# Routing and quarter hand-over between two feed-forward layers, put in another order

**Profiler page.** One profiled execution on the slowest core, in us unless ns is written; L12 is line 12 of the kernel. 1 busy time (PEld: TensorE's weight loads), 2 busy tenths in 40 slices (PEclk: granted clock), 3 DMA queues, 4 the chain that ended last, 5 costly groups with the idle time before them and its releaser, 6 DMA issues.

```text
span 406.1 us, 6924 instructions
## 1 busy us (share of the span) xinstructions
PE 379.2 (93%) x2266; PEld 329.3 (81%) x2266; DVE 297.5 (73%) x604; ACT 223.0 (55%) x447; POOL 183.8 (45%) x207
## 2 busy tenths in 40 slices
PE   5798899999989898799999999999999999999996
PEld 5687789999889788678788878888788888888885
DVE  5689688798688866777677767676877667666674
ACT  4789976567756545554645454444454444444521
POOL 5988444513662113656444154554345344353420
PEclk9999999999999999899999999999999999999999
DMA  5911101110000000222221221222242352323101
GB/s 126 306 41 52 49 19 44 51 46 0 2 9 20 20 8 2 78 79 79 77 79 52 79 71 48 78 79 77 80 116 77 87 162 77 116 80 94 62 0 52
DMA packets 20786, 27.16 MB, mean 67 GB/s; under 512 B 10896, under 2 KB 13584, under 8 KB 20752
## 3 DMA queue, kind: packets, MB, share of 16 engines
q1 hardware_dynamic: 20480, 26.47, 22.5%
q10 hardware_dynamic: 272, 0.26, 0.2%
HBM read 24.36 MB, written 1.05 MB: 63 GB/s over the span
## 4 chain that ended last, share of the span: by engine, by line
PE 55%; DVE 4%; issue 2%; POOL 1%; ACT 1%; DVEq 0%; ACTq 0%; POOLq 0%
PE bank L1348 15%; PE bank L1350 15%; PE bank L1349 15%; PE bank L1245 2%; PE bank L1268 1%; PE bank L1226 1%; PE bank L1206 1%; PE bank L1472 1%; POOL wl L587 1%; PE bank L1437 1%; DVE t_t L1040 1%; DVE t_t L1033 1%; DVE h_t L1057 1%; PE bank L1300 0%; PE bank L1258 0%
## 5 line engine op out<-in xcount | busy, mean ns | idle before, releaser
L587 POOL TENSOR_TENSOR wl<-wraw,wh 128x768 fp32r<-128x768 f32 x48 | 88.8, 1851 | 102.3 <-DVE hl L1062 102.3
L1348 PE MATMUL bank<-xh,wh 128*128 128x512 f32 (+1 forms) x280 | 106.0, 379 | 2.5 <-DVE t_t L1033 2.3
L1350 PE MATMUL bank<-xh,wl 128*128 128x512 f32 (+1 forms) x280 | 100.3, 358 | 0.0
L1349 PE MATMUL bank<-xl,wh 128*128 128x512 f32 (+1 forms) x280 | 100.2, 358 | 0.0
L688 ACT ACTIVATE hh<-h_t 128x512 fp32r<-128x512 f32 (+1 forms) x72 | 40.3, 559 | 89.0 <-DVE h_t L1057 78.4
L1062 DVE TENSOR_TENSOR hl<-h_t,hh 128x512 fp32r<-128x512 f32 (+1 forms) x72 | 45.0, 625 | 24.7 <-ACT hh L688 24.5
L1348 PEld LDWEIGHTS bank<-xh,wh 128*128 128x128 f32 x280 | 53.1, 189 | 10.1 <-issue 2.8
L1033 DVE SCALAR_TENSOR_TENSOR t_t<-s_t,bank 128x512 f32<-128x512 f32 (+1 forms) x72 | 42.8, 595 | 24.9 <-ACT s_t L832 24.5
L1350 PEld LDWEIGHTS bank<-xh,wl 128*128 128x128 f32 x280 | 53.0, 189 | 8.1
L1349 PEld LDWEIGHTS bank<-xl,wh 128*128 128x128 f32 x280 | 53.2, 190 | 6.9
L1348 PE MATMUL bank<-hh,wh 128*128 128x512 f32 (+1 forms) x140 | 49.8, 356 | 1.9 <-DVE hl L1062 1.8
(11 more groups left out here) (121 smaller groups left out, 577.7 us busy)
## 6 DMA issues: line engine op xcount, KB each, us to landing
wraw<-w SPq DMA_DIRECT2D x54, 384.0 KB, 3.1
kbd<-khl SPq DMA_DIRECT2D x80, 8.0 KB
kbd<-khl SPq DMA_DIRECT2D x40, 16.0 KB
x<-x_in SPq DMA_DIRECT2D x2, 256.0 KB, 3.7
ctx_v<-ctx_in SPq DMA_DIRECT2D x2, 256.0 KB, 6.6
x<-x_in SPq DMA_DIRECT2D x1, 512.0 KB, 5.8
ot<-sel_in SPq DMA_DIRECT2D x1, 512.0 KB, 5.2
out<-x SPq DMA_DIRECT2D x4, 128.0 KB, 3.1
```

The source lines that it names most:

```text
L587: ops.tensor_tensor(wl[:, slot, :], src, wh[:, slot, :].bitcast(F32), ALU.subtract).then_inc(F.w_split, 1)
L1348: nc.tensor.matmul(o, wh[:, slot, w_sl], rh, start=first, stop=False, skip_group_check=reopened)
L1349: nc.tensor.matmul(o, wh[:, slot, w_sl], rl, start=False, stop=False, skip_group_check=reopened)
L1350: return nc.tensor.matmul(o, wl[:, slot, w_sl], rh, start=False, stop=stop, skip_group_check=reopened)
```

**Starting point.**

| | before |
|---|---|
| time, median of 3 runs | 408.66 us (408.49 to 410.19) |
| profiled execution: its time, its span | 408.22 us, 406.1 us |
| TensorE matmuls busy | 379.2 us (93%) |
| VectorE busy | 297.5 us (73%) |
| ScalarE busy | 223.0 us (55%) |
| GpSimd busy | 183.8 us (45%) |
| mean granted TensorE clock | 0.996 |

**Reference program.**

```python
x = x + tanh(g_xattn[0]) * attn0(layernorm(x), ctx)
x = x + tanh(g_ffn[0])   * ffn0(layernorm(x))            # silu(x@gate) * (x@up) @ down
x = x + tanh(g_xattn[1]) * attn1(layernorm(x), ctx)
...
router_logits = x @ gate_w.T
sel_w, sel_e = top_k(router_logits, 8);  sel_w = softmax(sel_w)
masked_w = zeros.at[rows, sel_e].set(sel_w)
g = einsum('th,eih->tei', x, w_gate_proj);  u = einsum('th,eih->tei', x, w_up_proj)
h = silu(g) * u * masked_w[:, :, None]
out = einsum('tei,ehi->th', h, w_down_proj)
x = x + tanh(g_ffn[1]) * out
```

**Patch.** In steps 22 to 26 (and for the second routing in steps 44 to 46) calls change place:

- VectorE: the routing's second half (`route_choose`: which logits are the 8 highest) leaves `route` in step 22 and goes behind the multiply of step 23. `route_low` goes behind the gate of its step. In step 25 `add_quarter` goes ahead of `split_h`.
- ScalarE: `route_high` goes behind the conversion of weights `w_high`. In step 24 the last quarter's `take_out` goes ahead of `round_h`.
- TensorE: `route_transposes` goes behind `up`; in step 24 `spread` goes behind `down`.

```diff
--- before.py
+++ after.py
@@ -887,8 +887,6 @@
                 gate(s)
                 if s - 1 in ROUTED:
                     route_exp(ROUTED.index(s - 1))
-                if s - 2 in ROUTED:
-                    route_high(ROUTED.index(s - 2))
                 if s in START:
                     tick1(START[s], 0)
                 for k, n in beside(s, 0):
@@ -896,10 +894,14 @@
                 m = s - MOE0 + PREP
                 if 0 <= m < 2 * MC:
                     w_high(F0 + m)
+                if s - 2 in ROUTED:
+                    route_high(ROUTED.index(s - 2))
+                if s == MOE0:
+                    take_out(QP - 1)
                 round_h(s)
                 if s == STEPS - ROWS:
                     take_out(QP + 1)
-                if s and first(s):
+                if s and first(s) and s != MOE0:
                     take_out(pass_of(s) - 1)
                 for k, n in beside(s, 1):
                     tick(k, n + 1)
@@ -1100,6 +1102,8 @@
                 routing.wait(done)
                 ops.tensor_tensor(ew[:], lg[:], top[:, :, 0:1].to_broadcast([P, HT, EXPERTS]), ALU.subtract
                                   ).then_inc(R.d_ready, 1)
+
+            def route_choose():
                 for t in range(HT):
                     done = routing.mark(ops.match_replace(rep[:, t, :], top[:, t, :], lg[:, t, :], NEG))
                 routing.wait(done)
@@ -1134,21 +1138,24 @@
             for n in range(ALONE + 1):
                 tick0(n)
             for s in range(STEPS):
+                if s == MOE0 + 1:
+                    add_quarter(BACK_AT[s])
                 if s:
                     split_h(s - 1)
-                if s - 2 in ROUTED:
-                    route_low(ROUTED.index(s - 2))
                 if s in START:
                     tick1(START[s], 0)
                 for k, n in beside(s, 0):
                     tick(k, n + 1)
-                if s in BACK_AT:
+                if s in BACK_AT and s != MOE0 + 1:
                     add_quarter(BACK_AT[s])
                 gate(s)
+                if s - 2 in ROUTED:
+                    route_low(ROUTED.index(s - 2))
                 if s >= MOE0:
                     weigh(s)
                 multiply(s)
                 if s - 1 in ROUTED:
+                    route_choose()
                     route_norm(ROUTED.index(s - 1))
                 for k, n in beside(s, 1):
                     tick(k, n + 1)
@@ -1492,8 +1499,6 @@
                     turn_over(WARM[n + 2])
             for s in range(STEPS):
                 gate(s)
-                if s - 2 in ROUTED:
-                    route_transposes(ROUTED.index(s - 2))
                 if s in START:
                     scores(A[1], START[s] * 2 * HT)
                 if s in BACK_AT:
@@ -1507,10 +1512,12 @@
                 if s > MOE0 and (s - MOE0) % CPQ == 0:
                     spread(s)
                 up(s)
+                if s - 2 in ROUTED:
+                    route_transposes(ROUTED.index(s - 2))
+                if s and s not in BACK_AT:
+                    down_rows(s - 1) if by_rows(s - 1) else down(s - 1)
                 if s == MOE0:
                     spread(s)
-                if s and s not in BACK_AT:
-                    down_rows(s - 1) if by_rows(s - 1) else down(s - 1)
                 for k, n in beside(s, 1):
                     tick(k, n)
                 if s in BACK_AT:
```

**Forecast.** The prediction took TensorE, busy in 93% of the span, to bound the kernel. Terms of 0.3 (spread), 0.7 (down products) and 1.0 us (`ot` wait) summed to 2.0 us, giving 406.7 us, range 405.7 to 408.4 us.

**After the run.** Run time stayed within half a per cent, down by 0.41%.

The kernel took 406.79 us (median of 13 runs, 406.60 to 408.44) against 408.66 us before (13 runs, 408.09 to 410.19): 1.87 us less, ratio 0.9959 with a 95% interval of 0.9949 to 0.9969. The profiled execution took 406.6 us, with a span of 404.4 us.

What follows compares the result with a forecast made beforehand.

Steps and rivals of the forecast that it cites:

- the terms for the spread product and for the down products ahead of it: Steps 23 to 25: spread of step 24 starts 0.3 us earlier; down products of step 23 ahead of it give 0.7 us.
- TensorE's wait for `hl` shrinks by 1.0 us, 0.8 us of it stay: Step 23: with the routing's second half behind the next multiply, hl comes 1.0 us earlier; about 0.8 of 1.81 us stay.
- The clock that comes back is mostly waited away ahead of the spread, with an idle of some 1.5 us: Ahead of step 24's spread: TensorE arrives early and idles some 1.5 us, mostly waiting away the time the clock returns.
- The spread comes 0.3 us earlier, and 0.7 us are gained because the down products of step 23 now lie ahead of it: Spread of step 24 at 172.1 instead of 172.39; with some 0.7 us of down products ahead, step 25's gate products 1.0 us earlier.
- The routing chain on VectorE sets the spread: Step 24: the spread product started at 172.39 behind the routing's last remainder on VectorE; estimated at 172.1, 0.3 us earlier.
- The routing chain keeps its length: First routing, on VectorE: the chain's length stays unchanged and only its neighbours start earlier.
- The 0.97 us wait for `ot` goes: Last quarter's transposes: their 0.97 us wait goes, since ot is taken out while ScalarE would wait for the multiply.
- The second routing has no TensorE wait to remove: Second routing: no TensorE wait to remove, so no gain was counted there.
- The way to a slower kernel: Steps 25 and 26: new idle brings the low clock (1.6 us) and the routing chain ends 1 us later, giving 409.3 us.

**Why the prediction held, and which step of it failed.**

The forecast was 406.7 us, between 405.7 and 408.4; the kernel took 406.79 us, 1.87 us less than before, where the forecast sum was 2.0 us. The sum came out, but the terms for the spread product and for the down products ahead of it were put down to the wrong part of the change, and that they still came out near is luck.

**Main cause.** Two waits of TensorE in steps 23 to 25 were shortened, by two parts that work alone and add up (0.79 and 0.74 us). Taking the last quarter out ahead of the rounded `h` brought the kernel by itself from 408.66 to 407.87 us: the transposes no longer wait 0.97 us for `ot`, that quarter as ScalarE takes it out. Moving the second half of the routing behind the next multiply (the split) brought it by itself to 407.92 us: `hl` of step 22, the remainder that its down products need, comes 1.1 us earlier, counted from the up products of step 23, and with it the spread product of step 24, which needs the routing's turned weights, 0.84 us earlier. Both together took 407.16 us, 1.50 us less than before. The order of the turned weights (their transposes behind the up products, the spread behind the down products) adds 0.37 us to that. By itself it makes the kernel 1.49 us slower (410.15 us); part of this can be the low clock, which held up the transposes in the trace of that run.

Point by point:

- *TensorE's wait for `hl` shrinks by 1.0 us, 0.8 us of it stay.* Right: 1.81 us became 0.72 us.
- *The clock that comes back is mostly waited away ahead of the spread, with an idle of some 1.5 us.* Right, and shown; the idle was 1.98 us. With the last quarter taken out earlier and nothing else changed, TensorE ran at a granted clock of 1.00 in the 3.4 us behind its wait for `hl`, where the trace of before has 0.54, and the spread came at 8.66 us against 8.65 us after the up products of step 23.
- *The spread comes 0.3 us earlier, and 0.7 us are gained because the down products of step 23 now lie ahead of it.* This step failed. In the trace of after the spread came 0.10 us earlier and the gate products of step 25 0.81 us, where 0.3 and 1.0 us were forecast, and the down products are not what was gained. Without the new order of the turned weights, with only the routing split and the quarter taken out earlier, the down products lie behind the spread as before, and the gate products of step 25 come just as early (8.83 us against 8.86 us): the spread itself comes earlier there, at 7.81 us instead of 8.65 us. The new order gives that back, as ScalarE copies the turned weights behind a weight conversion; the spread starts at 8.55 us and TensorE has the down products ahead of it, to no gain. So two errors nearly cancelled: at those gate products the split was worth 0.84 us by itself, where the forecast had the spread 0.3 us earlier, and the new order nothing, where it had 0.7 us.
- *The routing chain on VectorE sets the spread.* This step failed too; what set it was a queue: GpSimd's `wl`, the remainder of the weights, waits for `hl`, its norm scalars come behind `wl`, ScalarE's layer norm `xn` for the next attention waits for those (2.15 us before), and the copy of the turned weights stands behind `xn` in ScalarE's order. Moving `xn` behind that copy, on top of the split, brought the spread from 7.81 to 7.06 us and the time from 407.92 to 407.24 us. Only then does VectorE's routing end last. That run shows the queue's price with the split made. In the kernel before, the chain of waits in its trace shows the queue, but the same move left the spread at 8.64 us and the time at 408.63 us: in that trace the low clock held up the gate products that ScalarE's tanh needs. With only the quarter taken out earlier, at full clock and with the routing not split, the transposes ended at 170.04 + 0.61 = 170.65 us and the copy behind `xn` started at 171.55 us. No run has all of the split, the quarter and the moved `xn`.
- *The routing chain keeps its length.* It did not: from the up products of step 23 to the end of the norm it took 5.65 us before and 4.91 us after. VectorE's multiply by the mask lasted 1.24 us in the one and 0.29 us in the other. No gain could come of it as long as the queue above ended later: with the split alone the transposes ended 0.82 us before their copy started.
- *The 0.97 us wait for `ot` goes.* Right: by itself that part moved the down products of step 24 from 14.07 to 13.13 us after the up products of step 23.
- *The second routing has no TensorE wait to remove.* Wrong by a little: the transposes of the second half's turned weights waited 0.15 us there, the split alone makes 0.74 us of that, and with the transposes behind the up products nothing of it is left but 0.16 us for `h_t`. That is where this part of the change pays.
- *The way to a slower kernel: the new idle ahead of the spread brings a low clock into later steps.* The idle came (1.98 us); in the traced run no low clock followed it. Nine of the 13 runs of after took 406.60 to 406.79 us at a mean granted clock of 0.998 or more; the four at 0.991 to 0.996 took 407.89 to 408.44 us. Where in those four the clock was low is not shown, as the traced run was not among them, so whether this way was taken there stays open.

The Trainium skill (Perfetto Trace Analysis, Tensor Engine Instruction (MATMUL, LD_WEIGHTS)) says that ScalarE, VectorE and GpSimd work strictly in the order of their queues. The trace agrees: with the split alone the transposes of the turned weights ended at 169.20 + 0.61 = 169.81 us, and their copy on ScalarE, queued behind `xn` and a tanh, started at 170.63 us.

**What to carry to other kernels.**

Before a gain is put down to the engine that computes a value, follow that value's last reader back through its own queue: an operation with its inputs ready can wait behind an unrelated one whose input comes from a third engine. Moving an operation earlier helps only the chain that ends last, and an order that fills a wait on TensorE may delay the very operand that the wait is for; making each part alone, and all parts but one, shows which of them pays. A part that is worth nothing where it was put can still pay at the second place where the same code runs.

**What the runs showed of the hardware.**

GpSimd held VectorE up when both read two operands from SBUF, the core's on-chip memory. In the kernel before, a VectorE multiply of 128x128 elements took 1.24 us, from 167.30 us on, beside GpSimd's `wl` (166.55 to 168.39 us); in the trace of after the same multiply took 0.29 us, and the comparison ahead of it, which fell into the end of `wl`, 0.50 instead of 0.29 us. First the trace of before, then that of after:

```profile
167.30 1.24 DVE L1110 TENSOR_TENSOR ew<-ew,rep 128x128 f32<-128x128 f32 x1
```

```profile
166.55 1.84 POOL L587 TENSOR_TENSOR wl<-wraw,wh 128x768 fp32r<-128x768 f32 x1 [2.75 <-DVE hl L1062]
```

```profile
167.27 0.50 DVE L1110 TENSOR_TENSOR rep<-rep,lg 128x128 f32<-128x128 f32 x1
167.81 0.29 DVE L1114 TENSOR_TENSOR ew<-ew,rep 128x128 f32<-128x128 f32 x1
```

```profile
165.77 1.85 POOL L587 TENSOR_TENSOR wl<-wraw,wh 128x768 fp32r<-128x768 f32 x1 [1.66 <-DVE hl L1064]
```

`wl` itself took 1.84 us and 1.85 us. The multiplies beside a `wl` that read one operand from PSUM, the memory that the matmuls write, kept their 0.69 us. The Trainium skill (SBUF — State Buffer, Who interferes with whom) says that a VectorE instruction with two SBUF inputs contends with a GpSimd instruction that reads SBUF, and that the later of the two is blocked until the other ends. The traces agree in that the slow multiply ended at 168.54 us, 0.15 us behind the end of `wl`, and the slow comparison of after at 167.77 us, 0.15 us behind it too; a multiply that started only at that end and took its 0.29 us would have ended 0.14 us later.

The low clock does not follow from the code alone: runs of the kernel before had mean granted clocks from 0.990 to 1.000. A wait of 1.81 us at the same place was followed by a granted clock of 0.54 in the trace of before and of 1.00 in that of the kernel with only the last quarter taken out earlier, an edit that lies behind that stretch.

What the low clock costs depends on whether the slowed products are what the next step waits for. In the trace of before the spread came as early as at full clock (8.65 and 8.66 us after the up products of step 23); in the kernel before with `xn` moved, ScalarE's tanh waited 2.50 us, and what ended that were the slowed gate products. Of 23 runs of the kernel before, the twelve with a mean clock of 0.995 or 0.996 took 408.52 to 408.84 us, the seven with 1.000 took 408.48 to 408.87 us, and the one with 0.991 took 408.64 us; in a later series three at 0.990 to 0.992 took 409.05 to 409.49 us. Where the clock was low in those runs is not shown.
